# Experts in pairs of half tiles: 83 pairs in place of 115 tiles

**Trace summary.** How to read it: one execution, slowest core, us unless ns; L and a number is a source line. 1 busy time by engine, 2 the same in 40 slices (tenths; PEclk the granted TensorE clock), 3 DMA queues, 4 the chain that set the end, 5 groups by cost and what they waited for, 6 DMA issues and landing times.

```text
span 526.3 us, 16704 instructions
## 1 busy us (share of the span) xinstructions
PE 477.2 (91%) x5267; PEld 431.8 (82%) x5268; DVE 392.2 (75%) x1037; ACT 331.7 (63%) x802; POOL 281.4 (53%) x333
## 2 busy tenths in 40 slices
PE   6766999999999999999999999889989999999980
PEld 5443999999999999999999999679888878888850
DVE  4887669999999999999999997745555544555427
ACT  4786676766766667666666666106777666777730
POOL 6885004447264372552734626424777777777740
PEclk8998899999999999999999999998999999999995
DMA  8990885574754836626437175413333333322128
GB/s 340 218 174 0 329 289 211 208 277 156 281 179 191 327 133 249 223 78 258 149 135 251 38 291 245 151 40 79 92 89 89 84 91 87 81 51 51 36 72 319
DMA packets 38867, 87.43 MB, mean 166 GB/s; under 512 B 6623, under 2 KB 30016, under 8 KB 34100
## 3 DMA queue, kind: packets, MB, share of 16 engines
q1 hardware_dynamic: 32980, 79.89, 46.6%
q0 software_dynamic: 5344, 6.91, 4.1%
q10 hardware_dynamic: 512, 0.23, 0.2%
HBM read 74.14 MB, written 16.96 MB: 173 GB/s over the span
## 4 chain that ended last, share of the span: by engine, by line
PE 74%; POOL 7%; DVE 7%; issue 7%; DMA 3%; ACT 1%; POOLq 0%; SPq 0%; DVEq 0%; ACTq 0%
PE score L635 19%; PE acc L653 7%; PE acc L657 7%; PE acc L655 7%; PE score L632 7%; PE acc L750 6%; PE score L762 5%; PE route L762 5%; PE spare L750 3%; PE score L742 3%; PE score L750 2%; POOL w_sb L474 2%; POOL yt L557 1%; DVE x_sb L1220 1%; POOL w_sb L458 1%
## 5 line engine op out<-in xcount | busy, mean ns | idle before, releaser
L635 PE MATMUL score<-big 128*128 (+1 forms) x1014 | 159.2, 275 | 0.0
L861 ACT ACTIVATE p<-score 128x512 f32<-128x512 f32 x169 | 101.0, 598 | 75.5 <-PE score L635 56.8
L557 POOL DMA_INDIRECT yt<-big x115 | 112.3, 976 | 44.6 <-ACT big L910 25.7
L1009 DVE TENSOR_TENSOR plo<-p,phi 128x512 f16<-128x512 f32 x169 | 120.4, 719 | 14.2 <-ACT phi L862 11.6
L653 PE MATMUL acc<-fx,phi 128*128 128x129 f16 x676 | 124.5, 220 | 1.5 <-DVE plo L1009 1.5
L657 PE MATMUL acc<-fx,plo 128*128 128x129 f16 x676 | 124.8, 222 | 0.0
L655 PE MATMUL acc<-fx,phi 128*128 128x128 f16 x676 | 124.3, 220 | 0.0
L862 ACT ACTIVATE phi<-score 128x512 f16<-128x512 f32 x169 | 100.6, 595 | 0.0
L632 PE MATMUL score<-idm,big 128*128 128x128 bf16 x676 | 93.6, 221 | 0.5 <-DVE big L956 0.5
L635 PEld LDWEIGHTS score<-big 128*128 128x128 f16 x1014 | 85.8, 99 | 4.2
L523 POOL DMA_INDIRECT xs<-pay,posi x52 | 66.7, 1282 | 26.7 <-DVE posi L1101 14.6
(11 more groups left out here) (154 smaller groups left out, 827.6 us busy)
## 6 DMA issues: line engine op xcount, KB each, us to landing
big<-adj_in SPq DMA_DIRECT2D x26, 1664.0 KB, 7.3
w_sb<-w_in SPq DMA_DIRECT2D x8, 1032.0 KB, 9.4
big<-xs SPq DMA_DIRECT2D x115, 65.0 KB, 1.8
xs<-padrow SPq DMA_DIRECT2D x1, 4160.0 KB, 32.7
big<-w_in SPq DMA_DIRECT2D x1, 3328.0 KB
w_sb<-yt SPq DMA_DIRECT2D x4, 512.0 KB, 5.0
yt<-big POOLq DMA_INDIRECT x115, 2.2
big<-w_in SPq DMA_DIRECT2D x1, 1664.0 KB
```

What stands on the lines that cost most here:

```text
L557: pool.indirect_dma_start(out=yt[:, :], out_offset=bass.IndirectOffsetOnAxis(ap=xg[:, c, D:D + 1].bitcast(i32), axis=0), in_=ys[:, c, :], ...
L635: last = mm(o, qk[:, a, cols], qk[:, c, ds(b * 256, 256)], start=False, stop=(n == 2 and j == 1), skip_group_check=True)
L861: A(p32[:, r, :], score[r][:, :], ACT.Exp)
L1009: V.tensor_tensor(plo[:, r, :], p32[:, r, :], phi[:, r, :], ALU.subtract).then_inc(lo_s, 1)
```

**Timings so far.**

| what | before |
|---|---|
| time, median of 3 runs (range) | 527.93 us (526.99 to 528.26) |
| the profiled execution: its own time, its span | 528.05 us, 526.3 us |
| granted TensorE clock, mean of the span | 0.969 |
| busy over the span: PE, DVE, ACT, POOL | 91%, 75%, 63%, 53% |
| first load of a tile's rows issued | 352.20 us |
| first transpose of a tile | 354.29 us |
| last scatter of results ends, has landed | 506.30 us, 508.69 us |
| last addition to x starts | 522.24 us |
| an idle piece of "issue" on TensorE in the chain, once in 12 tiles | 1.14 us |

**Task.**

```python
x = x + gnn(layernorm(x), adj, Wq, Wk)          # masked softmax attention, 3327 x 3327
# ffn, on xf = layernorm(x)
logits = xf @ Wr + br
topk_logits, topk_idx = top_k(logits, 2)
gates = softmax(topk_logits, axis=1)
for e in range(64):
    h = relu(xf @ W1[e] + b1[e])                # 128 -> 256
    y = h @ W2[e] + b2[e]                       # 256 -> 128
    out = out + combine[:, e:e + 1] * y
x = x + out
```

**Patch.** Each expert's rows are now cut into halves of 64 rows, at most 166 in all, and two halves that follow each other in the table form a pair: 83 pairs for 115 tiles. The two halves of a pair may belong to different experts. The rows move from the side of the moving operand to that of the weights: each half's 64 rows are weights, W1 and W2 move, and the two halves write partitions 0 to 63 and 64 to 127. The hidden values therefore come out by rows and are copied and transposed before the ReLU. ScalarE copies the second half's W2, VectorE its W1. The table has three lists (first experts, second experts, rows). The rows of a pair come in two transfers; ScalarE issues the second one of every fourth pair. The transposes of the gates and the b2 products move from the end to the stretch of the last block's routing, where they take the place of some filling products (`stay_awake`). Long removed parts, which stand in the listing above, are left out of this diff, as are the changed names of semaphores.

```diff
-CAP = NPAD + P
+H = P // 2
+CAP = NPAD + H
 ROW = D + 2
-FTILES = (2 * N_TOK + N_EXP * (P - 1)) // P
+HALVES = (2 * N_TOK + N_EXP * (H - 1)) // H
+FPAIRS = -(-HALVES // 2)
 RING = 12
-TURNS = FTILES // RING
-REST = FTILES - TURNS * RING
+TURNS = FPAIRS // RING
+REST = FPAIRS - TURNS * RING
...
-        table = plo[0:1, 0, :].bitcast(i32)
-
-        combt = gf[0:N_EXP, 0:4 * P].rearrange("p (s u n) -> p s u n", s=2, u=2)
+        ntf, cin, cex, ends, last_row = (gf[:, n * N_EXP:(n + 1) * N_EXP] for n in range(5))
+        cnti, nti = (gf[:, n * N_EXP:(n + 1) * N_EXP].bitcast(i32) for n in (5, 6))
+        inds = [[p32[:, g, n * N_EXP:(n + 1) * N_EXP] for n in range(3)] for g in range(2)]
+        tv = sb("tv", [P, 2, 4], fp32)
+        table = plo[0:1, 0:2, :].rearrange("o s n -> o (s n)").bitcast(i32)
...
+        hc = p32f[:, 2 * P:6 * P].rearrange("p (s h n) -> p s h n", s=2, h=2)
+        ht = p32f[:, 6 * P:10 * P].rearrange("p (s h n) -> p s h n", s=2, h=2)
+        w1b = [p32f[:, (10 + 2 * s) * P:(12 + 2 * s) * P] for s in range(3)]
+        w1b.append(plo[:, 2:4, :].rearrange("p r n -> p (r n)").bitcast(fp32)[:, 0:HID])
+        w2b = phi[:, :, :].rearrange("p r n -> p (r n)").bitcast(fp32).rearrange("p (s n) -> p s n", s=4)
...
             def load_turn(it, n):
...
+                for c in range(n):
+                    if c % 4 == 0 and not (isinstance(it, int) and it * RING + c == 0):
+                        rows[:] = load_entries(sp, row_regs, it * (2 * RING) + (2 * P + 2 * c), XS_ROWS - H)
+                    wait_scattered(sp, it, c)
+                    for s in range(1 if c % 4 == 3 else 2):
+                        sp.dma_start(xg[H * s:H * s + H, c, :], xs[ds(rows[2 * (c % 4) + s], H), :])\
+                          .then_inc(xg_s[c], 16)
+            expert_pairs(sp, load_turn)
...
+            transpose_gates(0)
+            stay_awake(*idle, 8)
+            transpose_gates(1)
+            b2_share(0)
+            stay_awake(*idle, 4)
+            b2_share(1)
+            transpose_gates(2)
+            stay_awake(*idle, 8)
             for k in range(PAIRS):
                 route_step(BLOCKS - 1, 0, k)
                 if k == 8:
-                    stay_awake(*idle, 18)
+                    pe.wait_ge(accread_s, BLOCKS)
+                    b2_share(2)
+                    transpose_gates(3)
+                    stay_awake(*idle, 4)
             for n, c in enumerate((csum[:, :], c_all[:, 0, 0, :], c_all[:, 0, 1, :])):
                 last = mm(score[0][:, 0:N_EXP], ones[:, :], c, start=(n == 0), stop=(n == 2))
             last.then_inc(cnt_s, 1)
...
+            b2_share(3)
+            transpose_gates(4)
+            stay_awake(*idle, 28)
+            for g in range(2):
+                pe.wait_ge(tv_s, g + 1)
+                for c in range(2):
+                    last = mm(score[1][0:1, P * (2 * c + g):P * (2 * c + g) + P], tv[:, g, c:c + 1], id32[:, :],
+                              start=True, stop=True)
+                last.then_inc(tr_s, 1)
+                if g == 0:
...
+            def transpose_pair(it, c):
+                pe.wait_ge(xg_s[c], it * 32 + 32)
                 pe.wait_ge(xt_s, it * RING + (c + 1))
                 nc.tensor.transpose(xtp[c % 2][:, 0:P], xg[:, c, 0:D], id32[:, :]).then_inc(xtp_s, 1)
-            def hidden(it, c):
+            def hidden(it, c, first):
                 pe.wait_ge(xt_s, it * RING + (c + 3))
-                pe.wait_ge(w1s_s, it * RING + (c + 1))
-                pe.wait_ge(h0_s, it * RING + (c + 1))
-                pe.wait_ge(h1_s, it * RING + (c + 1))
+                pe.wait_ge(hc_s, it * RING + (c + 1))
+                pe.wait_ge(w1b_s, it * RING + (c + 1))
+                mm(hp[c % 2][0:H, 0:HID], xt[:, c % 2, 0:H], w1_sb[:, ds(first * W1C, HID)],
+                   start=True, stop=True, skip_group_check=True)
+                mm(hp[c % 2][H:P, 0:HID], xt[:, c % 2, H:P], w1b[c % 4],
+                   start=True, stop=True, skip_group_check=True).then_inc(hp_s, 1)
+            def transpose_hidden(it, c):
+                pe.wait_ge(hc_s, it * RING + (c + 3))
+                pe.wait_ge(relu_s, it * RING + (c + 1))
                 for h in range(2):
...
+                    last = nc.tensor.transpose(htp[c % 2][:, P * h:P * h + P], hc[:, c % 2, h, :], id32[:, :])
+                last.then_inc(htp_s, 1)
+            def results(it, c, first):
+                pe.wait_ge(relu_s, it * RING + (c + 3))
+                pe.wait_ge(w2b_s, it * RING + (c + 1))
                 if c >= 2:
                     pe.wait_ge(ys_s[c - 2], it + 1)
                 elif not isinstance(it, int) or it > 0:
                     pe.wait_ge(ys_s[c - 2 + RING], it)
                 for h in range(2):
-                    last = mm(yp[c % 2][:, 0:D], ht[:, c % 2, h, :], w2_sb[:, ds(e * HID + P * h, P)],
-                              start=(h == 0), stop=(h == 1))
+                    mm(yp[c % 2][0:H, 0:D], ht[:, c % 2, h, 0:H], w2_sb[:, ds(first * HID + P * h, P)],
+                       start=(h == 0), stop=(h == 1), skip_group_check=True)
+                    last = mm(yp[c % 2][H:P, 0:D], ht[:, c % 2, h, H:P], w2b[:, c % 4, P * h:P * h + P],
+                              start=(h == 0), stop=(h == 1), skip_group_check=True)
                 last.then_inc(yp_s, 1)
             pe.wait_ge(tab_s, 1)
+            pe.wait_ge(w1_in_s, 128)
             pe.wait_ge(w2_in_s, 7 * 16)
...
+            expert_regs = entry_registers(pe, "pe_expert", 12)
+            groups = [load_entries(pe, expert_regs[0:4], 0, N_EXP - 1), None, None]
+            def first_of(c):
+                return groups[c // 4 % 3][c % 4]
+            transpose_pair(0, 0)
+            transpose_pair(0, 1)
+            pe.wait_ge(b2a_s, 6)
+            hidden(0, 0, first_of(0))
+            transpose_pair(0, 2)
+            transpose_hidden(0, 0)
+            hidden(0, 1, first_of(1))
+            def pairs_turn(it, n):
+                groups[0] = held_entries(pe, expert_regs[0:4], N_EXP - 1)
                 for c in range(n):
...
+                    if n == RING or c + 3 < n:
+                        transpose_pair(it + (c + 3) // RING, (c + 3) % RING)
+                    if n == RING or c + 1 < n:
+                        transpose_hidden(it + (c + 1) // RING, (c + 1) % RING)
+                    if n == RING or c + 2 < n:
+                        hidden(it + (c + 2) // RING, (c + 2) % RING, first_of(c + 2))
+                    results(it, c, first_of(c))
+                    if c % 4 == 1 and (n == RING or c + 3 < n):
+                        g = (c + 3) // 4 % 3
+                        groups[g] = load_entries(pe, expert_regs[4 * g:4 * g + 4], it * RING + (c + 3), N_EXP - 1)
+            expert_pairs(pe, pairs_turn)
+            pe.wait_ge(xt_s, FPAIRS + 2)
+            pe.wait_ge(hc_s, FPAIRS + 2)
+            pe.wait_ge(relu_s, FPAIRS + 2)
+            transpose_gates(6, 2)
+            b2_share(6, 2)
...
+            def second_of(c):
+                return entries[c % 4]
+            def pair_in(it, c):
                 act.wait_ge(xtp_s, it * RING + (c + 1))
                 act.wait_ge(hp_s, it * RING + (c + 1))
                 A(xt[:, c % 2, :], xtp[c % 2][:, 0:P], ACT.Copy).then_inc(xt_s, 1)
-            def relu(it, c):
+            def copy_hidden(it, c):
                 act.wait_ge(hp_s, it * RING + (c + 3))
-                act.wait_ge(yp_s, it * RING + (c + 1))
-                A(ht[:, c % 2, 0, :], hp[c % 2][0][:, 0:P], ACT.Relu, bias=w1s[:, c % 2, HID:HID + 1])\
-                    .then_inc(h0_s, 1)
+                act.wait_ge(htp_s, it * RING + (c + 1))
+                A(hc[:, c % 2, :, :], hp[c % 2][:, 0:HID].rearrange("p (h n) -> p h n", h=2), ACT.Copy)\
+                    .then_inc(hc_s, 1)
+            def pick_w2(it, c, second):
+                if not isinstance(it, int) or it * RING + c >= 4:
+                    act.wait_ge(yp_s, it * RING + (c - 1))
+                A(w2b[:, c % 4, :], w2_sb[:, ds(second * HID, HID)], ACT.Copy).then_inc(w2b_s, 1)
             def result(it, c):
...
                 wait_scattered(act, it, c)
                 A(ys[:, c, :], yp[c % 2][:, 0:D], ACT.Copy, scale=xg[:, c, D + 1:ROW]).then_inc(ys_s[c], 1)
...
+            row_regs = entry_registers(act, "act_row", 4)
+            def row_entries(it, c):
+                return load_entries(act, row_regs, it * (2 * RING) + (2 * P + 2 * (c - 1)), XS_ROWS - H)
+            def load_second_half(it, c, rows):
+                wait_scattered(act, it, c)
+                act.dma_start(xg[H:P, c, :], xs[ds(rows[3], H), :]).then_inc(xg_s[c], 16)
+            act.wait_ge(rowtab_s, 1)
+            rows = row_entries(0, 3)
+            for c in range(2):
+                act.wait_ge(scat_s[c], 64 * (BLOCKS // 2 + (1 - c)))
+            load_second_half(0, 3, rows)
+            pick_w2(0, 0, second_of(0))
+            pick_w2(0, 1, second_of(1))
+            pair_in(0, 0)
```

(240 more changed lines are left out.)

56 lines of the change are left out of this document (10 added, 46 removed).

**After the run.** Change in run time: +2.4%.

The changed kernel took 539.78 us (median of four runs, 538.46 to 544.68) against 527.87 us for the kernel before (also the median of four): a ratio of 1.0245, with a 95% interval of 1.0177 to 1.0313. It is slower, by 12 us.

What follows compares the result with a forecast made beforehand. The prediction priced the expert stage at 1.65 us per pair from engine busy times, with scatters no longer limiting. From 528 us: 9 off for the stage, 3 tail, 3 drain, plus 1 table, giving 514 us; range 501 to 546.

Steps and rivals of the forecast that it cites:

- I take 1.65 us for a pair: Expert stage: each pair takes 1.65 us, so 83 pairs take 137 us, 9 us less than before.
- register loads for slack: Expert stage: register loads come every fourth pair on TensorE, ScalarE and VectorE, partly hidden; no size of their own.
- GpSimd's scatters set the pace before: Expert stage before the change: scatters start 1.27 us apart, 115 take 146 us; 83 alone would need 106 us.
- the two halves overlap in the array: TensorE, per pair: one half's end overlaps the other's start, products taking 0.68 and 0.56 us, 1.58 us in all.
- The three transposes: TensorE, per pair in the expert stage: three transposes take 0.34 us.
- The rival named in the forecast: TensorE: without overlap a pair takes at least 2.14 us, kernel about 555 us; no own chance, slower overall 0.27.
- ScalarE's four operations: ScalarE, per pair in the expert stage: four operations at 0.37 us each, at most 1.5 us.
- VectorE's copy and four activations: VectorE, per pair in the expert stage: a copy and four narrower activations, 0.35 us each, at most 1.75 us.
- a shorter drain: Outside the expert stage: about 3 us saved, since GpSimd no longer lags behind TensorE.
- The gain at the tail: Kernel's tail: the b2 additions leave it, saving about 3 us with their waits.
- The start: The longer table costs VectorE some 2 us, mostly hidden while the last scatters land; 1 us counted against.

**Why the prediction was wrong.**

The forecast was 514 us, faster; 539.8 us were measured, slower, though inside the range given.

**The main cause** is a wait that the forecast did not have. In the changed kernel ScalarE issues the load of the second half's rows of every fourth pair less than one step of 1.5 us before TensorE could transpose that pair (0.95 us in the case read in the trace, issued at 441.73), while 2.25 us pass from the issue to the transpose that it releases. TensorE waited for 19 of these 20 loads, 26.5 us in all. With the same load (and the read of its row) issued one pair earlier the kernel took 516.5 us, with all loads issued by SyncE 513.4 us, and with the late load on every second pair 572.6 us. The step that failed is "I take 1.65 us for a pair": a pair took 1.90 us from scatter to scatter, and so the stage grew by 9.3 us where it was to shrink by 9. The 1.65 us was built from busy times of engines alone, with register loads for slack, and never asked how far ahead of its use each load is issued. The diff shows that: the load for pair c+4 stands in ScalarE's step c, behind the copy of pair c+3, whose transpose TensorE has already made by then, and the transpose of pair c+4 opens TensorE's step c+1. The 1.8 us from issue to landing of a load stood in the page of the kernel before.

The other steps, one by one:

- That GpSimd's scatters set the pace before, at 1.27 us, was read from their distance, and it holds (1.287 us on average from first to last). After the change they follow at 1.90 us and wait for ScalarE's results for 58.6 us in total. They are no limit any more.
- That the two halves overlap in the array was right, and stronger than forecast. I expected the end of one to overlap the start of the other, 1.24 us for the six products. They start 10 ns apart or less and take about 1.0 us (0.48 us from the first hidden product at 440.08 us to the first result product, 0.54 us from there to the next transpose). The three transposes were priced at 0.34 us and take 0.48 us together with the idle piece of 0.17 us behind them (441.10 to 441.58). The two misses offset each other in part: TensorE needs 1.50 us for a pair, and 1.58 were forecast. The Trainium skill, page "TensorE: Matmul & The Clock Gate", section "Part 3: Packing small matmuls — row/col tiling", says that several matmuls can run concurrently in the same array when each has a tile position of its own, and that the column of this position follows from where the output starts. This trace agrees, with starts 10 ns apart or less for outputs in partitions 0 to 63 and 64 to 127. The rival named in the forecast, no overlap and 555 us, did not happen: the loss has another cause, although it has the same sign. That 539.8 us lies inside the range of 501 to 546 us is luck: nothing in the forecast stood for such a wait.
- ScalarE's four operations take 0.27, 0.41, 0.38 and 0.37 us, 1.43 us for a pair, against a bound of 1.5. VectorE's copy and four activations take 0.32 and 0.86 us, 1.18 against 1.75.
- A pair of 1.65 us was therefore good for a kernel without the late load: with the load one pair earlier a pair took 1.62 us (516.5 us in all), with all loads issued by SyncE 1.58 us (513.4 us). Their stages were 133.0 and 129.8 us long from first to last scatter, where the kernel before needed 146.7. That these times come so near to the forecast of 514 us is partly luck: with all loads on SyncE the stage alone gave 17 us, where the forecast counted 9 for it and 3 for a shorter drain, and a smaller gain at the tail and a later start took some of it back.
- The gain at the tail was put at 3 us and was 1.5: the additions to x take 7.8 us instead of 9.3. The b2 additions had two pieces of 0.75 us in the chain before, which is that much; the waits beside them, which I had added, were not regained.
- The start was put at 1 us more and was 2.2 (first scatter at 362.1 instead of 359.9 us).
- The 3 us for a shorter drain were counted twice. The stage was priced before by its scatters, which include the drain, so the 9 us of the stage already held them.

**What to carry to other kernels.**

When a change moves a transfer to another engine's stream of instructions, count the steps between its issue and its use in both engines' program order, and hold that lead against the time from issue to landing; a load may be cheap to issue and quick to land and still cost its whole shortfall each time. Add up busy times only after that: here the pair priced by them, 1.65 us, was within 5% of what was measured once the late load was moved (1.62 and 1.58 us). An idle time that comes at a fixed interval (every fourth pair) points to what is special about that iteration.

**What the runs showed of the hardware.**

- A load of 64 rows occupies its queue longer than one of 128 rows. The first line is of the kernel before, the second of the kernel after (ns, minimum, median, maximum):

```profile
L402 SPq DMA_DIRECT2D big<-xs x115: 332/333/343, 352.2 to 493.5; - x115
```

```profile
L412 SPq DMA_DIRECT2D big<-xs x146: 468/469/1325, 350.1 to 498.1; - x146
```

  Halving the load made its issue 41% dearer, 0.94 us for a pair instead of 0.33 for a tile, and its landing took 2.0 us instead of 1.8. Why is not settled here; no run changed the shape of the load alone. The Trainium skill, page "DMA: Bandwidth & Descriptors", section "Anatomy of one DMA — SWDGE (gpsimd) path", gives for transfers issued by GpSimd a fixed cost of about 2.0 us, to which the bytes add their time at 436 GB/s. The 1.8 and 2.0 us measured here for loads of 65 and 32.5 KB issued by SyncE are close to that, though the smaller load took longer.
- fp32 products of two halves, with weights of 64 columns each and outputs in different halves of the partitions, ran in the time of one: in the timeline of the kernel after, 0.107 us from one pair of 128-column instructions to the next (442.07 to 442.39 us in three steps), where a single one had taken 0.11 us in the kernel before.
- Late in the expert stage of the kernel after, TensorE waited for a load that was issued at 501.89 us and began again at 505.05. Behind that wait its products ran at half speed, the clock's lower level of 1.2 GHz: in the chain of waits the result products from 507.01 us stand 0.21 us apart, while at 442.07 us it was 0.11. The granted clock is 1.00 from 378 to 505 us, 0.50 from 506 to 508 and 1.00 again from 509 on. Such a stretch comes on top of the wait itself.
